# Two sets of spare rows for the scatters of a two-stage mixture-of-experts kernel

## Chip, core and metric

The kernel runs on 1 core of one Trainium2 chip. The metric is the device time of one execution in microseconds (us), lower is better; where several runs are given, the median counts.

## What is computed

A small vision and text model: an image tower of two linear-attention layers, then four residual blocks on 4 x 288 tokens of width 192: talking-heads attention, an encoder block whose feed-forward is a mixture of 8 experts with the best 2 chosen per token, single-head attention, and a second mixture of 8 experts with the best 1 per token. The change touches both mixtures. Cut to what matters:

```python
# first mixture (top 2)
logits = t @ gate_w.T + gate_b
top_val, top_idx = jax.lax.top_k(logits, TOPK)            # TOPK = 2
score = jax.nn.softmax(top_val, axis=-1)
cw = jnp.zeros((T, E), t.dtype).at[jnp.arange(T)[:, None], top_idx].add(score)
for e in range(E):                                         # E = 8
    he = jax.nn.gelu(t @ w1[e].T + b1[e], approximate=False)
    ye = he @ w2[e].T + b2[e]
    out = out + cw[:, e:e + 1] * ye
...
# second mixture (top 1)
expert_idx = jnp.argmax(probs, axis=-1)
h = jax.nn.silu(jnp.einsum('td,edf->etf', x, W1) + b1[:, None, :])
y = jnp.einsum('etf,efd->etd', h, W2) + b2[:, None, :]
```

## The kernel before

All in float32, one program per engine, ordered by semaphores written out by hand. Tokens number T = 1152. The kernel does not run every expert on every token. `route(s)` (s = 0 for the first mixture, 1 for the second) sorts the chosen (token, expert) pairs into tiles of 128 slots, each tile of one expert, and makes `slot_row[s]`: for each of the 128 lanes (partitions) of each tile the row of a table in HBM. There are `SLOTS` = 26 tiles in the first mixture and 16 in the second. A tile is seldom full, so a lane without a token gets a spare row instead: the table `tokens[s]` (input) and `results[s]` (output) have T x choices rows for tokens, then 128 spare rows, one per lane. `vec[:, V_SPARE + s]` holds each lane's spare row plus one (L1466). The spare rows of `tokens` are filled with zeros once at the very start by GpSimd (POOL): a memset of `zeros` (L1659) and four DMAs (L1664).

The work of a mixture, two tiles per step:

- POOL's queue (`mixture`, L1742 to L1774): `gather(n)` (L1753) is an indirect DMA that reads the 128 token rows of tile n into `xin`, `scatter(n)` (L1762) one that writes the 128 result rows from `yout[n % 2]` to `results`. The order is gather n+4, gather n+5, scatter n, scatter n+1. The gathers run four tiles ahead, so the last four scatters have none between them.
- TensorE (PE): turns of the gathered rows (L775, L776), the first product (L785, L795), the second (L822), after the loop the turning of the gates and the product with the second bias (L838, L844). ScalarE (ACT) applies the activation (L1064).
- VectorE (DVE): copies the expert's first weights (`place`, L1476), keeps the turned rows (L1490, L1493), copies the result of the second product from PSUM to `yout[p]` (`keep_out`, L1500), after the loop adds the bias product to `h` (L1519), then in `combine` adds the gathered back results to `h` (L1527), and goes on to the layer norm (L1113 and on).
- SyncE (SP): waits until all scatters have landed (L1873), then reads `results` back into `z` and `y` (L1877), then loads weights for the next mixture.

What sets the order around the change: two tiles scatter to the same spare row on each lane that is empty in both, so scatter n waits for the landing of scatter n-1, on the semaphores `st_y[s][0]` (even tiles) and `st_y[s][1]` (odd tiles):

```python
pool.wait_ge(ex_out[s], n + 3)                                   # yout written by DVE
if n:
    pool.wait_ge(st_y[s][(n - 1) % 2], 16 + 16 * ((n + 1) // 2)) # scatter n-1 landed
```

`keep_out` on DVE waits besides, before it overwrites `yout[p]`, for the landing of the scatter two tiles back (`dve.wait_ge(st_y[s][p], turn)`).

Elsewhere the change touches the start of DVE's part of the first of the four blocks (L1253 to L1257). There `lanes`, `wmix`, `lam_a` and `lam_b` are prepared after a layer norm and ahead of `keys_values`, whose copies (L1231, L1234) empty PE's banks; at the same time POOL adds a bias to all of `h` (L1696). At the very start of the program SP loads the image patches (L1799) and the convolution's weights (L1798) in parts, and PE multiplies them part by part (L410).

Of the kernel before, what the change touches and what calls it, by code (L numbers as in the profile page):

```python
# [13 lines left out]
ALU = mybir.AluOpType  # L14
# [20 lines left out]
T = B * N  # L35
# [23 lines left out]
CHOICES = [2, 1]  # L59
SLOTS = [(T * r + EX * 127) // 128 for r in CHOICES]  # L60
SLOTS = [s + s % 2 for s in SLOTS]
# [19 lines left out]
V_SPARE = V_F1 + L * NC4  # L81
# [19 lines left out]
def build(nc, a, out):  # L101
    with ExitStack() as ctx:
        def sb(name, shape, dt=F32):
            return ctx.enter_context(nc.sbuf_tensor(name, shape, dt))

        def sem(name):
            return ctx.enter_context(nc.semaphore(name))
# [7 lines left out]
        vec = sb("vec", [128, V_END])  # L115
# [70 lines left out]
        z = sb("z", [CP, TT, C])  # L186
# [48 lines left out]
        slot_f = slot_part[:, 3 * GMAX * (max(SLOTS) + 1):3 * GMAX * (max(SLOTS) + 1) + 3 * max(SLOTS)]\  # L235
# [5 lines left out]
        lane16 = sb("lane16", [CP, GMAX], BF16)  # L241
        lanes = sb("lanes", [CP, 128], BF16)
        slot_row = [sb(f"slot_row{i}", [128, SLOTS[i]], U32) for i in range(2)]
        eidf = sb("eidf", [1, max(SLOTS) + 2])
        eid = [sb(f"eid{i}", [1, max(SLOTS) + 2], U32) for i in range(2)]
        ms = sb("ms", [CP, 2 * B])
# [17 lines left out]
        qrec = sb("qrec", [128, 8, NH])  # L264


        ROWS = [T * r + 128 for r in CHOICES]
        tokens = [nc.dram_tensor(f"tokens{s}", (ROWS[s], C), F32).ap() for s in range(2)]
        results = [nc.dram_tensor(f"results{s}", (ROWS[s], C), F32).ap() for s in range(2)]

# [61 lines left out]
        gate_x = sem("gate_x")  # L332
        cw_ready = sem("cw_ready")
        zeros_ready = sem("zeros_ready")
        tokens_out = [sem(f"tokens_out{i}") for i in range(2)]
        in_slots = sem("in_slots")
        ld_w1 = [sem(f"ld_w1{i}") for i in range(2)]
# [758 lines left out]
        def _(dve):  # L1096
# [7 lines left out]
            def link(ins):  # L1104

                steps[0] += 1
                ins.then_inc(dve_step, 1)
                dve.wait_ge(dve_step, steps[0])
# [45 lines left out]
            for l in range(L):  # L1154
# [3 lines left out]
                for b in range(B):  # L1158
                    for p in range(2):
                        ps = take(("k", l, b, p))  # L1160
                        s = NC4 * b + 2 * p
# [89 lines left out]
            dve.wait_ge(ld_fused, LD_FUSED)  # L1251
            dve.wait_ge(fused_consts, 1)
            dve.tensor_scalar(lanes[:, :], consts[:, K_LO:K_LO + 128], 128.0, None, ALU.add)  # L1253
            dve.tensor_tensor(wmix[:, :], wmix[:, :], wdelta[:, :], ALU.mult).then_inc(wmix_ready, 1)
            dve.tensor_scalar(lam_a[:, :], lam[:, :], -2.0, 1.0, ALU.mult, ALU.add).then_inc(wmix_ready, 1)
            dve.tensor_scalar(lam_b[:, :], lam[:, :], 3.0, None, ALU.mult).then_inc(wmix_ready, 1)
# [136 lines left out]
            def route(s):  # L1393
# [16 lines left out]
                while d < r:  # L1410
# [52 lines left out]

                dve.scalar_tensor_tensor(out=slot_f[:, 1, 0:n], in0=slot_f[:, 1, 0:n], scalar=float(CP),
                                         in1=slot_f[:, 0, 0:n], op0=ALU.mult, op1=ALU.add)
                link(dve.tensor_scalar(slot_f[:, 2, 0:n], slot_f[:, 0, 0:n], 0.0, vec[:, V_SPARE + s:V_SPARE + s + 1],  # L1466
                                       ALU.is_equal, ALU.mult))
                dve.scalar_tensor_tensor(out=slot_row[s][:, :], in0=slot_f[:, 1, 0:n], scalar=-1.0,  # L1468
                                         in1=slot_f[:, 2, 0:n], op0=ALU.add, op1=ALU.add).then_inc(ex_out[s], 1)

# [179 lines left out]
        def _(pool):  # L1650
# [4 lines left out]
                               pattern=[[-1, 128]], channel_multiplier=1).then_inc(consts_ready, 1)  # L1655
            pool.wait_ge(consts_ready, 1)

            zeros = z[0:64, 0, :]
            pool.memset(zeros, 0.0).then_inc(zeros_ready, 1)  # L1659
            pool.wait_ge(zeros_ready, 1)  # L1660
            for s in range(2):
                for p in range(2):
                    r0 = ROWS[s] - 128 + 64 * p
                    pool.dma_start(tokens[s][r0:r0 + 64, :], zeros).then_inc(st_y[s][p], 16)  # L1664
            def power(n, tiles, rows):

                pool.wait_ge(ln_var, n + 1)
# [74 lines left out]
            def mixture(s):  # L1742
# [13 lines left out]

                def scatter(n):
                    pool.wait_ge(ex_out[s], n + 3)
                    if n:

                        pool.wait_ge(st_y[s][(n - 1) % 2], 16 + 16 * ((n + 1) // 2))
                    pool.indirect_dma_start(results[s],  # L1762
                                            bass.IndirectOffsetOnAxis(ap=slot_row[s][:, n:n + 1], axis=0),
                                            yout[n % 2], None).then_inc(st_y[s][n % 2], 16)
# [217 lines left out]
```

## Time and profile before

| | us |
|---|---|
| runs, median of 3 (lowest, highest) | 1046.11 (1042.27, 1048.22) |
| the profiled execution, its own time | 1041.38 |
| its span on the core | 1039.3 |
| PE busy in the span | 904.8 (87%) |
| DVE, ACT, POOL busy | 539.8, 419.2, 259.4 |

The span is the time between the first and last recorded instruction of the profiled execution. The chain of waits that ended last is followed back from the end and is by its shares 78% PE and 16% DVE. The first mixture's tiles run from about 701 us to 827 us, the second's from about 945 us to 1024 us.

### The profile page before, as it was taken

How to read it: one execution, taken by the hardware profiler on the slowest of the kernel's cores; microseconds unless marked ns; L12 is line 12 of the kernel's file. 1: busy time of each engine (PE TensorE's matmuls, PEld its weight loads, DVE VectorE, ACT ScalarE, POOL GpSimd, SP SyncE). 2: the span in 40 equal slices, each digit the busy share in tenths (PEclk: the TensorE clock that was granted, in tenths of full speed). 3: DMA queues.
4: the chain of work that ended last, by engine and by line, in shares of the span. 5: the costliest groups of instructions: out<-in, count | busy, mean ns of one | idle time of the engine just before them, and what ended most of it. 6: DMA issues, size and time to landing. Idle time of an engine off the chain costs nothing.

```text
span 1039.3 us, 20978 instructions
## 1 busy us (share of the span) xinstructions
PE 904.8 (87%) x7284; PEld 738.8 (71%) x7285; DVE 539.8 (52%) x1715; ACT 419.2 (40%) x1132; POOL 259.4 (25%) x388
## 2 busy tenths in 40 slices
PE   7688889879999999998799999737999907985996
PEld 3458759657888888887576666637999905784996
DVE  0496496474444646444455666674433374375333
ACT  0262553413553544543246666303555401411552
POOL 1100100242322323320323333104444211012431
PEclk9899899889999999999899999957999956976997
DMA  9700000020000000000000000192111091042112
GB/s 356 246 1 1 1 0 1 1 92 1 2 2 2 2 3 2 2 2 3 1 0 2 2 2 1 26 270 83 44 44 43 31 217 34 1 156 85 44 39 84
DMA packets 27996, 50.07 MB, mean 48 GB/s; under 512 B 4476, under 2 KB 21740, under 8 KB 27020
## 3 DMA queue, kind: packets, MB, share of 16 engines
q1 hardware_dynamic: 23756, 40.55, 13.3%
q0 software_dynamic: 4160, 8.46, 2.5%
q8 instruction: 50, 0.82, 0.3%
q14 instruction: 30, 0.25, 0.1%
HBM read 41.13 MB, written 7.86 MB: 47 GB/s over the span
## 4 chain that ended last, share of the span: by engine, by line
PE 78%; DVE 16%; issue 2%; DMA 2%; ACT 1%; POOL 0%; SPq 0%; ACTq 0%; DVEq 0%; POOLq 0%
PE bank L585 11%; PE bank L822 8%; PE bank L594 7%; PE bank L667 6%; PE bank L785 6%; PE bank L553 5%; PE bank L603 4%; PE bank L677 3%; PE bank L795 3%; PE bank L410 3%; PE bank L560 2%; PE bank L693 2%; DVE st L1113 2%; PE bank L470 2%; PE bank L444 2%
## 5 line engine op out<-in xcount | busy, mean ns | idle before, releaser
L585 PE MATMUL bank<-low,qg 96*120 96x288 f32 x464 | 133.4, 410 | 0.5 <-DVE low L1234 0.5
L1669 POOL TENSOR_TENSOR rstd<-ve,mhalf 96x3 f32<-96x3 f32 (+1 forms) x44 | 35.6, 810 | 325.6 <-DVE ve L1119 325.6
L1274 DVE TENSOR_REDUCE nm<-bank 120x1 f32<-120x288 f32 x116 | 53.1, 457 | 109.7 <-PE bank L585 108.2
L1705 POOL TENSOR_TENSOR qg<-low,wlT 96x240 f32<-96x240 f32 x116 | 68.9, 596 | 161.1 <-PE bank L585 143.6
L978 ACT ACTIVATE pt<-bank,nm 120x288 f32<-120x288 f32 x116 | 58.1, 501 | 108.3 <-DVE nm L1274 107.9
L594 PEld LDWEIGHTS bank<-wms,pt 121*96 121x96 f32 x696 | 84.9, 162 | 16.6 <-issue 0.6
L594 PE MATMUL bank<-wms,pt 121*96 121x120 f32 x696 | 90.1, 265 | 0.4 <-ACT big L989 0.4
L585 PEld LDWEIGHTS bank<-low,qg 96*120 96x120 f32 x464 | 76.7, 183 | 18.0 <-issue 2.1
L822 PE MATMUL bank<-low,big 128*128 x504 | 87.5, 329 | 0.7 <-ACT big L1064 0.7
L822 PEld LDWEIGHTS bank<-low,big 128*128 128x128 f32 x504 | 81.6, 189 | 3.8 <-issue 3.8
L667 PE MATMUL bank<-low,qg 96*126 96x288 f32 x224 | 75.8, 421 | 0.9 <-DVE low L1234 0.9
L1047 ACT ACTIVATE yT<-bank,nm 126x288 f32<-126x288 f32 x112 | 55.7, 500 | 46.1 <-DVE nm L1363 45.9
L1064 ACT ACT_TABLE_LOAD x21 | 26.9, 1283 | 113.5 <-PE bank L795 113.5
L1753 POOL DMA_INDIRECT big<-tokens,slot_row x42 | 46.3, 1103 | 99.6 <-DVE slot_row L1468 48.5
L1363 DVE TENSOR_REDUCE nm<-bank 126x1 f32<-126x288 f32 x112 | 50.4, 453 | 40.0 <-PE bank L667 39.7
L1476 DVE COPY low<-big 128x1152 f32 x42 | 31.9, 761 | 71.8 <-PE bank L785 68.7
L1064 ACT ACTIVATE big<-bank,low 128x128 f32<-128x128 f32 x252 | 67.9, 397 | 1.5 <-PE bank L785 1.1
L785 PE MATMUL bank<-big,low 128*128 128x128 f32 x504 | 67.4, 285 | 0.4 <-DVE big L1490 0.4
L1737 POOL TENSOR_TENSOR qg<-low,hmask 96x126 f32<-96x126 f32 x112 | 44.0, 394 | 92.7 <-PE bank L667 92.5
L785 PEld LDWEIGHTS bank<-big,low 128*128 128x128 f32 x504 | 62.3, 196 | 3.6 <-DVE big L1490 0.8
L1762 POOL DMA_INDIRECT results<-big,slot_row x42 | 41.6, 990 | 70.9 <-DMA results<-big,slot_row 43.3
L677 PEld LDWEIGHTS bank<-ident,yT 126*96 126x96 f32 x336 | 39.5, 126 | 21.4 <-ACT yT L1047 3.9
(234 smaller groups left out, 1682.0 us busy)
## 6 DMA issues: line engine op xcount, KB each, us to landing
low<-in_ew SPq DMA_DIRECT2D x16, 579.0 KB, 7.3
big<-in_patches SPq DMA_DIRECT2D x7, 1024.0 KB, 12.9
big<-in_ew SPq DMA_DIRECT2D x4, 1152.0 KB, 13.9
big<-in_ew SPq DMA_DIRECT2D x4, 768.0 KB, 19.4
tokens<-y SPq DMA_DIRECT2D x3, 864.0 KB, 17.5
z<-results SPq DMA_DIRECT2D x8, 216.0 KB, 3.9
low<-in_qkv_w SPq DMA_DIRECT2D x2, 768.0 KB, 10.6
big<-in_ew SPq DMA_DIRECT2D x4, 384.0 KB, 12.4
```

What stands on the lines that cost most here:

```text
L553: mm = pe.matmul(ps[0:CP, 0:N], w[:, k, C * j + CP * o:C * j + CP * o + CP], yT96[:, k, N * b:N * b + N], start=(k == 0), stop=(k == CK - 1))
L585: mm = pe.matmul(bank[v % 3][0:MR, 0:N], qg[v % 4][0:r, k, :], kT[0:r, k, N * b:N * b + N], start=(k == 0), stop=(k == CK - 1))
L594: mm = pe.matmul(bank[3 + v % 2][0:CP, MR * c:MR * c + MR], pt[v % 4][:, CP * c:CP * c + CP], wms[v % 4][:, :], start=True, stop=True)
L667: pe.matmul(bank[u % 3][0:HC * n, 0:N], qb[u % 4][:, 0:HC * n], kT[0:CP, o, N * b:N * b + N], start=True, stop=True).then_inc(mh_s, 1)
L677: mm = pe.transpose(bank[3 + u % 3][0:CP, HC * n * c:HC * n * (c + 1)], P_rows[u % 4][0:HC * n, CP * c:CP * c + CP], ident[0:HC * n, 0:HC ...
L785: mm = pe.matmul(half[p][q][:, f, :], w1s[p][:, 128 * (HH * q + f):128 * (HH * q + f) + 128], xsT[p][:, 1 - q, :], start=(first and f == 0 ...
L822: mm = pe.matmul(bank[6 + p][:, 0:C], hidS[p][:, f, :], w2all[:, bass.ds(e, 1), C * f:C * f + C], start=(f == 0), stop=(f == FC - 1))
L978: act.activation(pt[v % 4][0:MR, :], bank[v % 3][0:MR, 0:N], ACT.Exp, bias=nm[v % 4][0:MR, :], accum_out=sums[v % 4][0:MR, :]).then_inc(tk ...
L1047: act.activation(P_rows[u % 4][0:HC * n, :], bank[u % 3][0:HC * n, 0:N], ACT.Exp, bias=nm[u % 4][0:HC * n, :]).then_inc(mh_exp, 1)
L1064: ins = act.activation(hidS[p][:, f, :], bank[2 + 2 * p + q][:, 128 * (f % HH):128 * (f % HH) + 128], func, bias=w2all[:, bass.ds(e, 1), F ...
L1274: dve.tensor_reduce(nm[v % 4][0:MR, :], bank[v % 3][0:MR, 0:N], AX.X, ALU.max, negate=True)\
L1705: pool.tensor_tensor(qg[u][0:CP, :, :].rearrange("p k (h n) -> p k h n", h=H), qT[0:CP, :, n0:n0 + RT].unsqueeze(2).to_broadcast([CP, CK, ...
```

## The change

The spare rows are doubled: 256 after the token rows instead of 128. Even tiles use the first 128, odd tiles the second 128. A table `spare_row[s]` of the spare row (plus one) for each lane and tile takes the place of the one column of `vec`: POOL writes 0 and 128 alternately into it at the start, DVE adds the column of `vec` later, and `route` reads it as its in1. The zero fill of `tokens` covers 256 rows in four DMAs of 128 rows each. Scatter n waits for scatter n-2 instead of n-1.

```diff
+        spare_row = [sb(f"spare_row{i}", [128, SLOTS[i] // 2, 2]) for i in range(2)]
...
-        ROWS = [T * r + 128 for r in CHOICES]
+        ROWS = [T * r + 256 for r in CHOICES]
...
             dve.tensor_scalar(lanes[:, :], consts[:, K_LO:K_LO + 128], 128.0, None, ALU.add)
+            dve.wait_ge(spare_zeroed, 4)
+            for s in range(2):
+                dve.tensor_scalar(spare_row[s][:, :, :], spare_row[s][:, :, :], vec[:, V_SPARE + s:V_SPARE + s + 1], None,
+                                  ALU.add).then_inc(spare_ready, 1)
+            dve.wait_ge(spare_ready, 2)
...
-                link(dve.tensor_scalar(slot_f[:, 2, 0:n], slot_f[:, 0, 0:n], 0.0, vec[:, V_SPARE + s:V_SPARE + s + 1],
-                                       ALU.is_equal, ALU.mult))
+                link(dve.scalar_tensor_tensor(out=slot_f[:, 2, 0:n], in0=slot_f[:, 0, 0:n], scalar=0.0,
+                                              in1=spare_row[s].rearrange("p a b -> p (a b)"),
+                                              op0=ALU.is_equal, op1=ALU.mult))
...
-            zeros = z[0:64, 0, :]
+            zeros = z[0:64, 0:2, :].rearrange("p i c -> p (i c)")
...
-                    r0 = ROWS[s] - 128 + 64 * p
-                    pool.dma_start(tokens[s][r0:r0 + 64, :], zeros).then_inc(st_y[s][p], 16)
+                    r0 = ROWS[s] - 256 + 128 * p
+                    pool.dma_start(tokens[s][r0:r0 + 128, :].rearrange("(i p) c -> p i c", p=64), zeros.rearrange("p (i c) -> p i c", i=2))\
+                        .then_inc(st_y[s][p], 16)
+            for s in range(2):
+                for p in range(2):
+                    pool.memset(spare_row[s][:, :, p], 128.0 * p).then_inc(spare_zeroed, 1)
...
-                    if n:
-
-                        pool.wait_ge(st_y[s][(n - 1) % 2], 16 + 16 * ((n + 1) // 2))
+                    if n >= 2:
+
+                        pool.wait_ge(st_y[s][n % 2], 16 + 16 * (n // 2))
```

The order of the instructions on POOL's queue in the mixtures is the same; their waits are not. At the end of the first mixture, the last gathers and the last six scatters, before (`st_y00` is the semaphore of even, `st_y01` that of odd tiles):

```order
L1753 DMA big<-tokens,slot_row 128x192 [waits ex_tp0] x2
L1762 DMA results<-big,slot_row 2432x192 [waits st_y01,ex_out0]
L1762 DMA results<-big,slot_row 2432x192 [waits st_y00,ex_out0]
L1762 DMA results<-big,slot_row 2432x192 [waits st_y01,ex_out0]
L1762 DMA results<-big,slot_row 2432x192 [waits st_y00,ex_out0]
L1762 DMA results<-big,slot_row 2432x192 [waits st_y01,ex_out0]
L1762 DMA results<-big,slot_row 2432x192 [waits st_y00,ex_out0]
```

and with the change:

```order
L1766 DMA big<-tokens,slot_row 128x192 [waits ex_tp0] x2
L1775 DMA results<-big,slot_row 2560x192 [waits st_y00,ex_out0]
L1775 DMA results<-big,slot_row 2560x192 [waits st_y01,ex_out0]
L1775 DMA results<-big,slot_row 2560x192 [waits st_y00,ex_out0]
L1775 DMA results<-big,slot_row 2560x192 [waits st_y01,ex_out0]
L1775 DMA results<-big,slot_row 2560x192 [waits st_y00,ex_out0]
L1775 DMA results<-big,slot_row 2560x192 [waits st_y01,ex_out0]
```

The first scatter of each pair (even) waited for an odd one and now waits for an even one, the second the other way round. On DVE at the first block, before:

```order
L1253 TENSOR_SCALAR lanes<-consts 96x128 [waits fused_consts,ld_fused]
L1254 TENSOR_TENSOR wmix<-wmix,wdelta 121x120
L1255 TENSOR_SCALAR lam_a<-lam 128x3
L1256 TENSOR_SCALAR lam_b<-lam 128x3
L1231 COPY low<-bank 96x288 [waits mm_dve,wmix_ready]
```

and with the change:

```order
L1256 TENSOR_SCALAR lanes<-consts 96x128 [waits fused_consts,ld_fused]
L1259 TENSOR_SCALAR spare_row<-spare_row,vec 128x26 [waits spare_zeroed]
L1259 TENSOR_SCALAR spare_row<-spare_row,vec 128x16
L1262 TENSOR_TENSOR wmix<-wmix,wdelta 121x120 [waits spare_ready]
L1263 TENSOR_SCALAR lam_a<-lam 128x3
L1264 TENSOR_SCALAR lam_b<-lam 128x3
L1234 COPY low<-bank 96x288 [waits mm_dve,wmix_ready]
```

Two instructions come in, and `wmix` waits for both.

## Rows read from the trace of the kernel before

**Rows 1.** Stretches: start:end, length, busy of each engine, granted clock, DMA share, GB/s.

```profile
750.00:800.00 50.00, 50.00 (x417) 47.83 (x416) 20.64 (x48) 24.55 (x73) 24.91 (x23) 1.00 0.14 43
950.00:1000.00 50.00, 50.00 (x417) 47.71 (x417) 16.98 (x47) 24.32 (x68) 21.67 (x22) 0.95 0.13 42
```

**Rows 2.** Waits of POOL, 640 to 1040 us: total us, times, longest us.

```profile
POOL results L1762 <- DMA results<-big,slot_row: 43.3, 20, 2.7
```

**Rows 3.** Timeline, one step of the first mixture: start, length, engine, line, [idle before].

```profile
787.62 0.75 DVE L1476 COPY low<-big 128x1152 f32 x1
787.86 1.34 POOL L1753 DMA_INDIRECT big<-tokens,slot_row  x1 [0.30 <-issue]
...
790.66 0.36 DVE L1500 COPY big<-bank 128x192 f32<-128x192 f32 x1 [1.50 <-PE bank L822]
...
792.63 0.99 POOL L1762 DMA_INDIRECT results<-big,slot_row  x1 [2.12 <-DMA results<-big,slot_row]
...
794.58 0.76 DVE L1476 COPY low<-big 128x1152 f32 x1 [3.56 <-PE bank L785]
```

**Rows 4.** Timeline, end of the first mixture.

```profile
826.47 0.36 DVE L1500 COPY big<-bank 128x192 f32<-128x192 f32 x1 [1.60 <-PE bank L822]
...
828.57 3.92 DVE L1519 TENSOR_TENSOR h<-h,bank 96x192 f32<-96x192 f32 x12 [1.74 <-PE bank L844]
828.85 0.97 POOL L1762 DMA_INDIRECT results<-big,slot_row  x1 [2.73 <-DMA results<-big,slot_row]
```

**Rows 5.** The chain that ended last, 815 to 850 us: start, us, what.

```profile
824.88 0.27 issue
825.15 2.95 DMA results<-big,slot_row
...
828.85 2.33 DMA results<-big,slot_row
...
832.02 3.62 DMA y<-results
...
835.75 1.08 DVE h L1527 x3
```

**Rows 6.** DMA issues of 805.6 to 807 us, a gather behind another: us to landing.

```profile
big<-tokens,slot_row POOLq DMA_INDIRECT x1, 3.0
```

**Rows 7.** Timeline, end of the second mixture.

```profile
1023.88 0.36 DVE L1500 COPY big<-bank 128x192 f32<-128x192 f32 x1 [1.60 <-PE bank L822]
...
1025.81 0.97 POOL L1762 DMA_INDIRECT results<-big,slot_row  x1 [2.29 <-DMA results<-big,slot_row]
1025.97 1.34 DVE L1519 TENSOR_TENSOR h<-h,bank 96x192 f32<-96x192 f32 x4 [1.74 <-PE bank L844]
...
1028.24 1.85 SPq L1877 DMA_DIRECT2D z<-results  x4
...
1032.47 4.04 DVE L1527 SCALAR_TENSOR_TENSOR h<-z,s12b,h 96x192 f32<-96x192 f32 x12
```

**Rows 8.** DMA issues, 1012 to 1040 us: KB each, us to landing.

```profile
z<-results SPq DMA_DIRECT2D x4, 216.0 KB, 3.7
```

**Rows 9.** Queues, 2 to 11 us: packets, MB, share of 16 engines.

```profile
q0 software_dynamic: 128, 0.20, 5.8%
```

**Rows 10.** Timeline of weight loads, 9.5 to 12 us.

```profile
11.08 0.30 PEld L410 LDWEIGHTS bank<-big,low 128*128 128x128 f32 x2 [0.78 <-DMA big<-in_patches]
```

**Rows 11.** Timeline of POOL and DVE ahead of the first attention.

```profile
220.77 5.11 POOL L1696 TENSOR_TENSOR h<-h,row 96x2304 f32<-96x2304 f32 x1 [2.43 <-DVE y L1129]
220.87 5.04 DVE L1255 TENSOR_SCALAR lam_a<-lam 128x3 f32<-128x3 f32 x1
...
226.46 0.45 DVE L1231 COPY low<-bank 96x288 f32<-96x288 f32 x1 [0.48 <-PE bank L553]
```

**Rows 12.** Stretches in the bias products of the first and second mixture, columns as in rows 1.

```profile
831.00:832.00 1.00, 1.00 (x7) 0.77 (x5) 1.00 (x4) 0.00 (x0) 0.00 (x0) 1.00 0.00 0
1028.00:1030.00 2.00, 2.00 (x8) 1.71 (x7) 1.05 (x3) 0.00 (x0) 0.00 (x0) 0.50 0.31 91
```

More of the change, by code:

```diff
@@ L334, in build @@
         zeros_ready = sem("zeros_ready")
+        spare_zeroed = sem("spare_zeroed")
+        spare_ready = sem("spare_ready")
         tokens_out = [sem(f"tokens_out{i}") for i in range(2)]
```

## The prediction

> **What bounds the kernel now.** I began with where the wait that the change loosens stands. In POOL's waits between 640 and 1040 us the scatter's wait for the scatter before it is large, 43.3 us in 20 pieces [rows 2]. That number invites a forecast of 4%. So the next view is the stretches of 50 us in the middle of each mixture: PE is busy 50.00 of 50 us in both, in the first at the full clock, and POOL 24.91 and 21.67 [rows 1]. A wait of POOL can cost nothing there unless PE waits for POOL's scatters, and PE doesn't. One step of the timeline shows who does: DVE empties the second tile's result at 790.66, POOL sends that scatter only at 792.63, after 2.12 us of waiting for the scatter before, and nobody needs it before DVE fills the same `yout` one step later [rows 3]. That leaves the ends of the two mixtures, where SP waits until the last scatter has landed before it reads the results back.
>
> End of the first mixture: the chain that ended last goes DVE's copy, scatter 24 (landed after 2.95 us), scatter 25 (sent at 828.85, landed after 2.33 us), reading back of `y` (3.62 us), DVE's `combine` at 835.75 [rows 5]. DVE had copied tile 25 by 826.47 + 0.36 = 826.83, and POOL still waited 2.73 us for the landing of scatter 24 [rows 4]. This wait is on the path.
>
> End of the second mixture: the same scatter leaves at 1025.81, but DVE starts `combine` at 1032.47, right after its last addition of a bias product; these began at 1025.97 and are paced by PE. The read-back was issued from 1028.24 on [rows 7] and takes 3.7 us [rows 8], so it had landed at about 1031.9. There the scatter is off the path by some 0.5 us already, and stays so if it leaves earlier.
>
> **The change part by part**
>
> *Scatter 25 of the first mixture.* After the change it waits for scatter 23, which had landed long before (DVE itself has waited for it before it filled `yout[1]`), so only DVE's copy holds it. From the end of the copy of tile 24 to its scatter passed 0.27 us [rows 5]; 826.83 + 0.27 = 827.10. POOL is free by then, as scatter 24 takes it from 825.15 for 0.97 to 1.0 us. It left at 828.85 before, so it leaves 1.75 us earlier. Two indirect DMAs are now in flight. A lone scatter lands in 2.33 us; the nearest row with two in flight is a gather sent right behind another, which took 3.0 us [rows 6]. I take 2.33, as scatter 24 is already 1.95 us old when 25 leaves and the landing at 829.43 comes 1.3 us after the first one's. If it took 3.0, the gain would be 1.08. **Term: -1.75 us** (bounds -1.1 and -1.75). What is late next: DVE's additions of the bias product end at 828.57 + 3.92 = 832.49 [rows 4], and `combine` would start at 834.00. So they don't catch up, and the gain is kept. Behind `combine` is a chain of DVE, POOL and PE work that starts by that much earlier; SP's weight loads for the second mixture stand behind the read-back on its queue and move along with it.
>
> *Scatter 15 of the second mixture.* It leaves at 1023.88 + 0.36 + 0.27 = 1024.51 instead of 1025.81, 1.30 us earlier, under cover of PE's bias product. **Term: 0.** If the cover were gone, see the rivals.
>
> *All other scatters.* In the steps the second scatter moves from 792.63 to about 791.3, into a stretch in which DVE does nothing until its weight copy at 794.58 [rows 3]. The row shows what would happen otherwise: the second gather ran beside a weight copy and took POOL 1.34 us, against 0.99 for others. The Trainium skill, "SBUF — State Buffer", section "SBUF: two separate sides", says that DVE and GpSimd take a pair of ports in turns and that the loser stands still for a whole instruction, descriptor writing of GpSimd included. By row and rule alike the earlier scatter meets no such copy. Term: 0.
>
> *Zero fill.* Each of the four DMAs at the start doubles from 48 to 96 KB, 0.20 MB more. This is beside the convolution's loads, and PE waits there for one of them: 0.78 us at 11.08 us [rows 10]. Up to then every engine of the DMA is busy, and the four old ones took 5.8% of 16 engines over 9 us, 0.52 us [rows 9]. Twice the rows are twice the work: 0.52 us more ahead of that part of the patches, if all of it is served before, 0 if none, and 1.04 if the second half costs double. Whatever delays that part moves all of PE's product and everything behind it. I take **+0.52 us**, since the old ones all fell into this stretch. The Trainium skill, "DMA: Bandwidth & Descriptors", section "Queues, rings and completion order", has each engine take turns between its queues packet by packet; so the zero fill gets its turns although SP's queue is full, and the whole term falls ahead of the patches, against the lower end of 0. POOL's longer memset and four small ones end long before its first norm; no term.
>
> *DVE ahead of the first attention.* Two more `tensor_scalar` and a wait, in a place where DVE has been caught: `lam_a`, three elements per lane, took 5.04 us, from 220.87 until POOL's 5.11 us addition ended [rows 11]. Of the two new instructions the second should be caught in place of `lam_a`, and `wmix` and both `lam` come after POOL's end at 225.88. With about 0.2 us for each small instruction and 0.27 for `wmix` that is 226.5 to 226.9, where DVE's first copy of the keys started at 226.46 after 0.48 us of idling [rows 11]. So the copies start up to 0.45 us late. Covered: PE fills its eight banks in turn, so it needs the first of these back only eight claims later, and the lateness is hidden if one claim lasts over 0.06 us. The skill's same section on the ports would price a DVE that has lost its turn at POOL's whole instruction, 5.11 us; but that price is already paid by `lam_a`, and it isn't paid twice. Term: 0, bound +0.45.
>
> *Route.* One small instruction of two tensors in place of one with a column, twice: 0.
>
> **Sum:** -1.75 + 0.52 = -1.23 us on the profiled execution, 1041.38 to 1040.15. The median of the runs shown is 1046.11, 4.7 us above that execution; carried over, 1046.11 - 1.23 = 1044.9 us. What a measurement of this kernel can tell from no change is about 0.5%, 5.2 us: this forecast is "no change that can be told", with the sign to the good.
>
> **The rivals**
>
> *Slower: the second scatter lands no earlier.* Both scatters write 96 KB to HBM through the same queue; if the second's landing takes 2.33 + 1.75 = 4.1 us, the gain is gone and the zero fill is left: +0.52, 1046.6 us. From 3.56 us of landing on (2.33 + 1.23) the change is a loss. For it: the gather behind a gather took longer, 3.0 us, as did scatter 24, 2.95 [rows 5, 6]. Against: none of these comes near 3.56, and the engines are idle at that time.
>
> *More: the end of the second mixture counts too.* PE's bias product there ran the additions from 1025.97 to 1032.45 [rows 7], 6.48 us, against 3.92 us in the first mixture. The granted clock was 1.00 of 2.4 GHz in the first place and 0.50, 1.2 GHz, in the second [rows 12]. If the clock stays up in the second place, the additions end at 1029.9, and the read-back decides: issued 1.30 us earlier, at 1026.94, and landed 3.7 us later, 1030.6 [rows 7, 8]. `combine` starts 1.8 us earlier than in the profiled execution: -3.0 in all, 1043.1 us. In the opposite case, the lower clock in the first place, the additions end at 828.57 + 6.48 = 835.05, 1.05 us past 834.00, and the sum shrinks to -0.2, 1045.9 us. Against both: nothing in the change acts on the clock.
>
> *Much more: the wait binds inside the steps.* The 43.3 us of [rows 2] would come off: 1003 us. PE at 50.00 of 50 says no [rows 1].
>
> *The change doesn't do what it says.* Scatter 25 would still be held, by a wait on DVE's side or by POOL: that is the first rival's time, 1046.6.
>
> **Numbers.** The forecast as worked has 0.65, the second scatter landing no earlier 0.12 (with the change not taking hold), the clock of the bias products 0.15 (both ways), the wait inside the steps 0.02; 0.06 is left for something that no row shows, either way. The cases that are likely lie between 1043.1 and 1046.6; the terms' bounds (+0.67 for the landing, +0.52 and +0.45) stay within that or reach 1046.5. The runs themselves spread from 1042.27 to 1048.22, and a median of a few moves by 2 to 3 us. Together: 1041.0 to 1048.0. Faster by over 0.5% needs the steps' gain, or the clock case with the runs' spread: 0.08. Slower by over 0.5% needs something unseen or the spread on top of the first rival: 0.04. Within 0.5%: 0.88.
>
> **What would show it.** In the timeline after: scatter 25 within 0.3 us of the end of DVE's copy, 2.0 to 2.3 us behind scatter 24, landing in 2.3 to 3.0 us; `combine` of the first mixture 7.2 us after that copy's end rather than 8.92. POOL's wait of scatter for scatter gone, about 0 from 43.3. PE still 50 of 50 in the steps, and no step shorter. The first PE wait for patches some 0.5 us later than 11.08. DVE's `lam_a` short, and one of the new instructions about 5 us. The forecast is wrong if the steps get shorter, if the second scatter takes over 3.56 us to land, or if PE stands still after 226 us.

## The result, and the profile after

| | before | change |
|---|---|---|
| median of 14 runs each, us | 1043.13 | 1036.26 |
| lowest, highest | 1039.17, 1048.22 | 1035.37, 1038.33 |
| the profiled execution | 1041.38 | 1037.56 |
| its span | 1039.3 | 1035.7 |
| PE, DVE, ACT, POOL busy in it | 904.8, 539.8, 419.2, 259.4 | 901.5, 539.7, 418.4, 259.4 |

The ratio is 0.9944, interval 0.9923 to 0.9966: 0.56% faster, about 5.8 us, with a sign that is certain and a size that straddles the 0.5% bound; the forecast had given a gain of over 0.5% a chance of 0.08. (The two medians by themselves are 6.9 us apart.) The median lies 8.6 us below the 1044.9 forecast and 4.7 us below the lower end of the range. Of the 8.6 us, 3.0 are the anchor: the three runs shown had a median of 1046.11, all fourteen have 1043.13. The times of before fall into two groups, seven of 1039.17 to 1042.27 (median 1039.8) and seven of 1043.99 to 1048.22 (median 1047.5); the change has only the first kind. (Of the kernel before's 35 runs in the third batch below, two that took 1592.55 and 1138.24 us, at mean clocks of 0.55 and 0.80, are not counted.)

**POOL's wait.** In its waits from 640 to 1040 us the scatter's wait for another scatter [rows 2] has no row any more. What is left is waiting for DVE's copy:

```profile
POOL big L1766 <- PE bank L779: 65.1, 19, 5.7
...
POOL results L1775 <- DVE big L1509: 47.1, 41, 6.1
```

**The steps.** The stretches [rows 1] answer as before, PE 50.00 of 50 in both, so those 43.3 us were worth nothing there:

```profile
750.00:800.00 50.00, 50.00 (x420) 47.87 (x419) 20.44 (x47) 25.86 (x78) 24.05 (x23) 1.00 0.13 41
950.00:1000.00 50.00, 50.00 (x427) 47.79 (x427) 16.62 (x44) 25.39 (x74) 21.01 (x21) 0.97 0.14 44
```

**End of the first mixture.** The chain that ended last (start, us, what) goes straight from DVE's copy to the last scatter; scatter 24 isn't in it any more [rows 5]. `combine` starts 7.10 us after the copy's end at 828.18, where it was 8.92:

```profile
827.82 0.37 DVE big L1509
828.18 0.27 issue
828.45 2.33 DMA results<-big,slot_row
...
831.63 3.55 DMA y<-results
...
835.28 1.08 DVE h L1536 x3
```

**End of the second mixture.** The timeline that answers to [rows 7]:

```profile
1022.39 0.36 DVE L1509 COPY big<-bank 128x192 f32<-128x192 f32 x1 [1.60 <-PE bank L825]
...
1023.03 0.97 POOL L1775 DMA_INDIRECT results<-big,slot_row  x1 [0.99 <-DVE big L1509]
...
1023.89 4.14 PE L847 MATMUL bank<-b,cwT 8*96 8x192 f32 x24
1024.49 3.92 DVE L1528 TENSOR_TENSOR h<-h,bank 96x192 f32<-96x192 f32 x12 [1.74 <-PE bank L847]
1025.45 1.86 SPq L1890 DMA_DIRECT2D z<-results  x4
1028.45 4.06 DVE L1536 SCALAR_TENSOR_TENSOR h<-z,s12b,h 96x192 f32<-96x192 f32 x12
```

PE's bias product took 4.14 us; before it was 6.67 us in the same place. DVE's additions ended at 1028.41, and `combine` followed at once, 5.70 us after the copy's end instead of 8.23. The early scatter left at 1023.03 and the read-back, issued from 1025.45, held nobody up. This is the case of the rival "More", the clock staying up (there with `combine` 1.8 us earlier, here with 2.5).

**The start.** The queue of the zero fill, 2 to 11 us, moved 0.39 MB in place of 0.20 [rows 9], and PE's first longer wait for patches is at 11.66 instead of 11.08 [rows 10]:

```profile
q0 software_dynamic: 185, 0.39, 11.0%
```

```profile
11.66 0.30 PEld L413 LDWEIGHTS bank<-big,low 128*128 128x128 f32 x2 [0.85 <-DMA big<-in_patches]
```

The queue's share of 9 us grew from 0.52 to 0.99 us, and ACT's first pass after the convolution started 0.58 us later (36.48, 35.90 before).

**DVE ahead of the first attention.** The timeline that answers to [rows 11]:

```profile
221.97 5.18 DVE L1259 TENSOR_SCALAR spare_row<-spare_row,vec 128x26 f32<-128x26 f32 x2
227.19 0.28 DVE L1262 TENSOR_TENSOR wmix<-wmix,wdelta 121x120 f32<-121x120 f32 x1
227.39 0.16 DVE L1263 TENSOR_SCALAR lam_a<-lam 128x3 f32<-128x3 f32 x1
...
227.76 0.45 DVE L1234 COPY low<-bank 96x288 f32<-96x288 f32 x1
```

```profile
222.07 5.05 POOL L1709 TENSOR_TENSOR h<-h,row 96x2304 f32<-96x2304 f32 x1 [2.43 <-DVE y L1132]
```

`lam_a` takes 0.16 us and the new instructions together 5.18, next to POOL's addition of 5.05. Of the two new ones the first took 0.23 us; the second, which began within 0.1 us behind POOL's addition, took 5.04 and ended with it (227.15 and 227.12), as forecast. The trace agrees with the rule that the prediction took from "SBUF — State Buffer" in the Trainium skill, section "SBUF: two separate sides" (the loser of the shared ports stands still for the other's instruction): one instruction pays, and the ones behind it are short.

**The ledger of the two spans, -3.6 us.** Each entry is the difference of the distance between two events that stand in both timelines.

| stretch | before | change | difference |
|---|---|---|---|
| start to the end of tile 25's copy | 826.83 | 828.18 | +1.35 |
| to `combine` of the first mixture | 8.92 | 7.10 | -1.82 |
| to the first gather of the second | 109.45 | 108.64 | -0.81 |
| to the end of tile 15's copy | 79.04 | 78.83 | -0.21 |
| to `combine` of the second mixture | 8.23 | 5.70 | -2.53 |
| to the end | 6.83 | 7.25 | +0.42 |

Two things don't fit the forecast: -2.53 in a place that it had at 0, and a measured ratio that is larger than the whole ledger. Two other entries are not the change's own. The +1.35 stands almost whole at the first copy of the keys already (227.76 against 226.46 us), and this start lies between 224.39 and 229.21 in the 14 profiles of this study, 224.54 to 226.46 for programs that are the kernel before up to there. The -0.81 is one of two values: from `combine` to the first gather of the second mixture pass 108.5 to 109.1 us in seven profiles and 109.4 to 109.5 in the other seven, and the kernel with the old wait has both (108.66 in before_filler), the change too (109.39 in change_again).

### The profile page after: what moved, and what is told of

The parts are those of the page before. It is cut to its first block, busy times and chain, and to the rows that moved or that the text cites. A ratio compares the mean times of both kernels' runs of the same rounds, so it can differ in the third digit from the quotient of the medians.

```text
span 1035.7 us, 20982 instructions
## 1 busy us (share of the span) xinstructions
PE 901.5 (87%) x7284; PEld 737.0 (71%) x7285; DVE 539.7 (52%) x1717; ACT 418.4 (40%) x1132; POOL 259.4 (25%) x392
## 4 chain that ended last, share of the span: by engine, by line
PE 78%; DVE 16%; issue 2%; DMA 2%; ACT 1%; POOL 0%; SPq 0%; ACTq 0%; DVEq 0%; POOLq 0%
PE bank L588 11%; PE bank L825 8%; PE bank L597 7%; PE bank L670 6%; PE bank L788 6%; PE bank L556 5%; PE bank L606 4%; PE bank L680 3%; PE bank L798 3%; PE bank L413 3%; PE bank L563 2%; PE bank L696 2%; DVE st L1116 2%; PE bank L473 2%; PE bank L447 2%
## 5 line engine op out<-in xcount | busy, mean ns | idle before, releaser
L981 ACT ACTIVATE pt<-bank,nm 120x288 f32<-120x288 f32 x116 | 58.0, 500 | 108.5 <-DVE nm L1282 108.1
L680 PE MATMUL bank<-ident,yT 126*96 126x126 f32 x336 | 54.1, 269 | 0.4 <-ACT yT L1050 0.3
```

What stands on the lines that cost most here:

```text
L680: mm = pe.transpose(bank[3 + u % 3][0:CP, HC * n * c:HC * n * (c + 1)], P_rows[u % 4][0:HC * n, CP * c:CP * c + CP], ident[0:HC * n, 0:HC ...
L981: act.activation(pt[v % 4][0:MR, :], bank[v % 3][0:MR, 0:N], ACT.Exp, bias=nm[v % 4][0:MR, :], accum_out=sums[v % 4][0:MR, :]).then_inc(tk ...
```

## The experiments

The twelve kernels ran in three batches, each on one chip with 35 runs of the kernel before, 12 of each kernel. The theories were: the forecast's (one scatter on the path), the second mixture's end (its clock), the zero fill, and a chance that sits outside the change altogether.

### First batch: which part of the change

Here the kernel before had 1045.64 us (median of 35).

**The kernel before again (null_before),** unchanged, as the measure of chance.

> The kernel before, unchanged. Every theory: ratio 1.000. It gives a second profile of it and the granted clock of each of its runs. Theory 'clock' (part of the 5.8 us comes from where TensorE's clock falls and rises, and the kernel before falls now on the good side, now on the bad): its runs spread over 8 us again, the slow ones with a mean clock some 0.005 lower. Theory 'scatter' (all comes from scatters that leave earlier): runs within 3 us, equal clock.

Measured: 1047.41 us, 1.0021 (0.9987 to 1.0054).

**The old wait in both mixtures (old_wait),** with the doubled tables and the zero fill kept:

```diff
-                    if n >= 2:
-
-                        pool.wait_ge(st_y[s][n % 2], 16 + 16 * (n // 2))
+                    if n:
+                        pool.wait_ge(st_y[s][(n - 1) % 2], 16 + 16 * ((n + 1) // 2))
```

> The change with all but its wait: 256 spare rows, doubled zero fill, the new instructions, but scatter n waits for scatter n-1 again. Theory 'scatter': the gain is gone and the start-up's 0.6 us are left, ratio 1.0005 to 1.002. Theory 'clock by the start' (the later start of everything puts the clock's falls elsewhere): most of the gain stays, 0.995 to 0.998. In the profile combine of the first mixture starts 8.9 us after the end of DVE's copy.

Measured: 1047.76 us, 1.0029 (1.0000 to 1.0058). `combine` of the first mixture starts 8.34 us after the copy's end, not the 8.9 expected.

**The old wait in the second mixture alone (old_wait_second):**

```diff
-                    if n >= 2:
+                    if n and s == 1:
+                        pool.wait_ge(st_y[s][(n - 1) % 2], 16 + 16 * ((n + 1) // 2))
+                    elif n >= 2:
```

> The change with the old wait in the second mixture alone. By my prediction that wait is off the path: as fast as the change, 0.994 to 0.996. If the second mixture's last scatter matters (the additions end before the read-back now), 1.3 us slower than the change: 0.9955 to 0.9975.

Measured: 1045.74 us, 1.0004 (0.9971 to 1.0037).

**The zero fill late (late_zero),** behind POOL's first four norms, some 43 us into the program (the last lines stand behind a norm, in POOL's loop over them):

```diff
-                    r0 = ROWS[s] - 256 + 128 * p
-                    pool.dma_start(tokens[s][r0:r0 + 128, :].rearrange("(i p) c -> p i c", p=64), zeros.rearrange("p (i c) -> p i c", i=2))\
-                        .then_inc(st_y[s][p], 16)
...
+                if n == 0:
+                    for s in range(2):
+                        for p in range(2):
+                            r0 = ROWS[s] - 256 + 128 * p
+                            pool.dma_start(tokens[s][r0:r0 + 128, :].rearrange("(i p) c -> p i c", p=64), zeros.rearrange("p (i c) -> p i c", i=2))\
+                                .then_inc(st_y[s][p], 16)
```

> The change with its zero fill issued by POOL after the first four norms, at about 43 us, behind the convolution's loads. Start-up term right: PE's product ends about 1.0 us earlier than in the change (the whole zero fill of 0.99 us is off its path), and the time is 0.6 to 1.2 us below the change's, ratio 0.993 to 0.994. If the zero fill costs nothing at the start: as the change, 0.9944. If the clock's place decides: anything within 3 us of it.

Measured: 1046.66 us, 1.0005 (0.9967 to 1.0043). ACT's first pass after the convolution starts at 36.17 us, 0.3 us before the change's 36.48, where about 1.0 was expected.

By these medians nothing is worth anything, since the change with its zero fill moved, which has both of its waits, is no faster than the kernel before. The profiles say otherwise, stage by stage. With the old wait the chain at the end of the first mixture has both scatters in it, and `combine` comes 8.34 us after the copy's end ...

```profile
828.48 2.32 DMA results<-big,slot_row
...
831.55 2.33 DMA results<-big,slot_row
...
834.73 3.67 DMA y<-results
...
838.50 1.08 DVE h L1536 x3
```

... whereas the change, late_zero and old_wait_second have 7.10, 6.77 and 6.83. Not all of this is the wait: in old_wait's profile the clock was low in the first mixture's bias product (6.68 us), and in such executions the new wait has 7.98 and 8.11 us too (change_filler and zero_more below). With the clock up there the old wait has 8.28 in null_before (product 4.21 us) and 8.11 in old_wait_2 (4.14 us), which is the change but for its waits, against 6.77 to 7.10 with the new one. And the unchanged kernel in this batch shows the second mixture's end with the clock up for most of the bias product (5.14 us):

```profile
1023.77 5.14 PE L844 MATMUL bank<-b,cwT 8*96 8x192 f32 x24
...
1024.55 0.97 POOL L1762 DMA_INDIRECT results<-big,slot_row  x1 [2.62 <-DMA results<-big,slot_row]
...
1030.08 4.04 DVE L1527 SCALAR_TENSOR_TENSOR h<-z,s12b,h 96x192 f32<-96x192 f32 x12 [0.78 <-DMA z<-results]
```

DVE waits 0.78 us for the read-back: the last scatter, held until 1024.55, is on the path. With the old wait and the product at full clock all through (old_wait_second) the wait is 1.62 us:

```profile
1030.96 4.04 DVE L1528 TENSOR_TENSOR h<-h,bank 96x192 f32<-96x192 f32 x12 [1.74 <-PE bank L847]
1036.62 3.71 DVE L1536 SCALAR_TENSOR_TENSOR h<-z,s12b,h 96x192 f32<-96x192 f32 x11 [1.62 <-DMA z<-results]
```

So with the old wait the clock gives only a part of what it could there: DVE's additions are done and the read-back isn't.

What hides this in the medians is the share of each kernel's runs whose mean granted clock is below 0.912. Those take mostly 1045 to 1050 us, the others 1037 to 1043. In this batch they were 19 of 35 (before), 8 of 12, 10 of 12, 10 of 12 and 8 of 12. The profiles of the two kinds differ in two places, the start and the end of the first attention. At the start the same 16 matmuls of L553 take 5.37 us in null_before and 7.05 in null_2 (the same program, from the third batch):

```profile
221.95 5.37 PE L553 MATMUL bank<-yT,wqkv 96*96 96x288 f32 x16
```

```profile
219.87 7.05 PE L553 MATMUL bank<-yT,wqkv 96*96 96x288 f32 x16
```

Both begin at the granted clock 0.50; it is 1.00 from 225 us on in null_before, 3.0 us into the product, and from 226 us on in null_2, 6.1 us into it. At the end of the attention, stretches of 6 us of null_before and then of null_2, columns as in rows 1:

```profile
486.00:492.00 6.00, 4.47 (x141) 3.84 (x133) 1.90 (x7) 0.00 (x0) 0.00 (x0) 1.00 0.01 3
492.00:498.00 6.00, 3.62 (x84) 2.84 (x82) 2.50 (x11) 0.00 (x0) 0.00 (x0) 0.97 0.01 3
```

```profile
486.00:492.00 6.00, 5.03 (x124) 4.70 (x119) 0.78 (x3) 0.00 (x0) 0.00 (x0) 0.50 0.01 3
492.00:498.00 6.00, 5.46 (x44) 3.86 (x40) 1.48 (x5) 0.00 (x0) 0.00 (x0) 0.50 0.00 0
```

In the second the clock is down to 1.2 GHz from 486 us on, in a place where PE's work isn't overlapped. The same 72 matmuls of L603 in the two chains that ended last, null_before and then null_2:

```profile
488.28 1.75 PE bank L603 x72
```

```profile
489.21 3.23 PE bank L603 x72
```

From the first copy of the keys (L1231) to the first matmul of the next turning (L535) pass 276.24 us when the clock falls late and 282.01 when it falls early. Counted from the turning ahead of the copy, with the start of the attention in it, it is 284.6 us in nine of the 14 profiles (mean clocks from 0.912 up) and 291.9 in five (null_2, old_wait_second, late_zero, old_wait_first, change_3; 0.907 to 0.909). The late rise and the early fall always come together, and they make 7.3 of the 8 us between the groups. So the kind of an execution shows by 226 us, ahead of the place at 486 us and far ahead of the first scatter, behind 701 us.

### Second batch: the waits apart, and the clock's fall taken out

The kernel before had 1040.61 us; 3 of its 35 runs were of the low-clock kind.

**The change again (change_again).**

> The change, unchanged, again. The trace of two runs so far differs by 8 us in one place: at the end of the first attention TensorE's clock falls at 488 us in some executions and at 498 in others, on either side of work that the change does not touch. Theory 'clock, by chance' (each execution falls on one side or the other, whatever the scatters do): this time some of its runs are at 1043 to 1050 us, and the ratio lies between 0.996 and 1.001. Theory 'the change holds the clock up': all runs at 1035 to 1038.5 again, 0.9925 to 0.995.

Measured: 1038.18 us, 0.9979 (0.9958 to 1.0001).

**The old wait in the first mixture alone (old_wait_first):** the diff of old_wait_second with `s == 0`.

> The change with the old wait in the first mixture alone. By my term for scatter 25 it is 1.8 us slower than the change, side by side among the executions in which the clock falls late. In its profile: scatter 25 some 3.7 us behind scatter 24, combine 8.9 us after DVE's copy.

Measured: 1041.22 us, 1.0008 (0.9987 to 1.0029). Its profile has the old 8.19 us at the end of the first mixture and 5.71 us at the end of the second. The second place owes nothing to the first mixture's wait.

**Filler matmuls,** the identity times weights that are in place anyway, into a bank whose contents nobody needs any more, in PE's gaps at the end of the last image of the first attention; a wait for ACT's last exponential comes in with them, so that the bank is free; once on the kernel before (before_filler), once on the change (change_filler):

```diff
+            FILL = {("u", 2): 1, ("z", 2): 2, ("w", 0): 1, ("w", 1): 2, ("p", 1): 1, ("p", 2): 2}
...
+                    pe.matmul(bank[0][0:CP, 0:C], ident[:, 0:CP], wproj[:, 0, :], start=True, stop=True)
...
+                if v == NV + AHEAD:
+                    pe.wait_ge(tk_exp, NV)
...
+                        fill(FILL.get((stage, i), 0))
...
+            fill(12)
             pe.wait_ge(tp_added, NT * B)
```

> The kernel before, with matmuls of constants that nobody reads in TensorE's gaps of the last image of the first attention, about 480 to 502 us, and none elsewhere; the result is the same. Theory 'clock, by chance': the fall at 488 us is gone, no run is over 1043 us, and the median is 3 to 8 us lower, ratio 0.992 to 0.997. If the spread has another cause, the same two groups of runs stay.

Measured: 1039.72 us, 0.9987 (0.9966 to 1.0008), not the 0.992 to 0.997 expected. The clock is up through the place, in the profile and, by their mean clocks, in all 12 runs:

```profile
486.00:492.00 6.00, 5.62 (x146) 4.77 (x147) 1.69 (x6) 0.00 (x0) 0.00 (x0) 1.00 0.01 3
492.00:498.00 6.00, 5.96 (x61) 5.50 (x50) 3.08 (x14) 0.00 (x0) 0.85 (x1) 1.00 0.00 0
```

> The change with the same filler. Theory 'clock, by chance': all runs in one group, 1 to 1.5 us below before_filler, since the change's own terms are -1.8 and +0.6 us. Theory 'the change holds the clock up': as the change alone, 0.992 to 0.995, and no gain over it.

Measured: 1041.06 us, 0.9999 (0.9981 to 1.0017), 2.9 us above the change without filler. All but one run (1043.34 us, mean clock 0.911) are of the high-clock kind. It was expected 1 to 1.5 us below before_filler and is 1.3 above it. Its profile shows the clock down in the first mixture's bias product, and `combine` 7.98 us after the copy; but so do three profiles without filler. From turning to turning both fillers' profiles have the 284.6 us of the late kind, as without filler. That the filler removes the early kind is not shown: only 3 of 35 runs of the kernel before were of it on this chip, and it shows at 226 us already, ahead of the first filler. So a filler is no better version.

The change's own profile in this batch (change_again) has the low clock in the second mixture's bias product:

```profile
1023.15 6.55 PE L847 MATMUL bank<-b,cwT 8*96 8x192 f32 x24
...
1029.74 0.35 DVE L1528 TENSOR_TENSOR h<-h,bank 96x192 f32<-96x192 f32 x1 [0.29 <-PE bank L847]
1030.12 2.06 DVE L1536 SCALAR_TENSOR_TENSOR h<-z,s12b,h 96x192 f32<-96x192 f32 x6
```

`combine` comes 8.10 us after the copy, as in the kernel before with the low clock there (8.23) and old_wait_2 (8.17): here the new wait is worth nothing. That is the picture which the forecast drew, and it holds for such executions only.

### Third batch: repeats, and the zero fill doubled again

The kernel before had 1041.86 us (33 runs); 14 of them had a mean clock below 0.912.

**The change, a third time (change_3).**

> The change, unchanged, a third time, beside the kernel before and old_wait_2 on one chip. Theory 'terms plus chance': in every group of runs it lies 2 to 3 us below the kernel before, -1.3 us for scatter 25, -1.5 us for the second mixture's end, +0.3 us for the start; and the share of its runs over 1043 us is that of the others. Theory 'the change holds the clock up': no run of it over 1043 us while the others have some.

Measured: 1040.23 us, 0.9988 (0.9956 to 1.0019), 4 of 12 low.

**The kernel before, unchanged (null_2).**

> The kernel before, unchanged, again. Ratio 1.000 within its interval. From the end of DVE's copy of tile 25 to combine 8.2 to 8.4 us (8.92 in the execution that the prediction was made on, which would then be the odd one), at the second mixture's end 7.2 to 7.5 us from the copy to combine where the clock is up.

Measured: 1041.68 us, 0.9993 (0.9961 to 1.0026), 3 of 12 low.

**The change with the old wait in both (old_wait_2),** the diff of old_wait.

> The change with the old wait in both mixtures, a second time: 2 to 3 us slower than change_3 in the same group of runs, and 0.3 us slower than the kernel before. 8.2 to 8.4 us from DVE's copy to combine in the first mixture, 7.2 to 7.5 in the second with the clock up.

Measured: 1041.49 us, 1.0003 (0.9979 to 1.0028), 3 of 12 low.

**More zeros (zero_more):** the change and six more DMAs of 96 KB of zeros, to a table that nobody reads, behind the four:

```diff
+        more = nc.dram_tensor("more", (768, C), F32).ap()
...
+            for k in range(3):
+                for c in range(2):
+                    pool.dma_start(more[256 * k + 128 * c:256 * k + 128 * c + 128, :].rearrange("(i p) c -> p i c", p=64), zeros.rearrange("p (i c) -> p i c", i=2))\
+                        .then_inc(more_out, 16)
```

DVE waits for their landing in the first block, behind its first copies of the keys.

> The change with six more DMAs of zeros of 96 KB each right behind its four, to rows that nobody reads (0.59 MB on top of 0.39 MB). The start-up term in a larger dose: at 0.47 us for each 0.2 MB it is 1.4 us if all of it gets ahead of the patches' third part, and 0.4 us if only the first fifth does. In the profile PE's wait for patches grows from 0.85 us and ACT's first pass starts at 36.8 to 38 us instead of 36.4. If the zero fill costs nothing: 36.2 to 36.6.

Measured: 1040.22 us, 0.9981 (0.9946 to 1.0016), 3 of 12 low. ACT's first pass starts at 37.57 us instead of 36.36, the mean of the eight other profiles with the doubled fill:

```profile
37.57 1.27 ACT L911 ACTIVATE low<-bank,vec 128x512 f32<-128x512 f32 x2
```

That is 1.2 us for 0.59 MB, 0.41 us for the 0.20 MB of the change: zeros do stand ahead of the patches. That agrees with the rule that the prediction took from "DMA: Bandwidth & Descriptors" in the Trainium skill, section "Queues, rings and completion order" (each DMA engine takes turns between its queues), as does the share of 11.0% above. In the medians, though, 1.2 us more at the start didn't show.

Its profile is also the rival's "opposite case", the low clock in the first mixture's bias product. In its chain that ended last the scatters are gone, and PE's product and DVE's last addition stand ahead of `combine`:

```profile
832.30 6.49 PE bank L849 x24
...
838.82 0.36 DVE h L1531
...
839.20 1.08 DVE h L1539 x3
```

## Where the prediction was right and where it failed

**Right:** the steps. PE stayed at 50.00 of 50, and 43.3 us of waiting went away for nothing. Right too: what is late next at the end of the first mixture, DVE's part (`lam_a` short, one new instruction of 5 us), and that neither `keep_out` nor POOL holds scatter 25 in place of the wait. The first copy of the keys came right behind the small instructions, its 0.48 us of idling gone; PE didn't notice, as the 284.6 us from its turning ahead of them to the next are the same in both kernels.

**The first rival fell.** Sent 1.96 us behind scatter 24, scatter 25 lands in 2.33 us, far from 3.56. The two overlap for 0.4 us only, so this says little about scatters sent at once.

**Scatter 25, "Term: -1.75": right mechanism, mis-sized.** In the profile that the term came from, scatter 24 landed after 2.95 us [rows 5] and the two were 3.70 us apart. That was the odd one out: the six other profiles with the old wait there have 3.07 to 3.33 us, and 1.96 with the new. From the copy's end to `combine` the seven have 8.25 us on average (the four with the clock up in the bias product 8.30); with the new wait and the clock up five have 6.91. **The term is -1.3 us with the clock up.** With the clock low in that bias product (6.42 and 6.55 us, in change_filler and zero_more) `combine` comes at 8.0 and 8.1 us, and hardly anything of it is left.

**Scatter 15, "Term: 0": the step that failed.** "There the scatter is off the path by some 0.5 us already" is true of the profiled execution, whose clock fell in the bias product [rows 12], and was taken for the kernel's habit. The profiles, by the length of PE's bias product (24 matmuls):

| new wait there: product, us | copy to `combine` | old wait there: product, us | copy to `combine` | DVE's wait for the read-back |
|---|---|---|---|---|
| 4.14 (change) | 5.70 | 4.14 (before_filler) | 6.72 | 1.06 |
| 4.14 (old_wait_first) | 5.71 | 4.25 (old_wait_second) | 7.39 | 1.62 |
| 4.14 (late_zero) | 5.80 | 5.09 (old_wait) | 7.22 | 0.61 |
| 4.19 (change_3) | 5.75 | 5.14 (null_before) | 7.44 | 0.78 |
| 4.21 (zero_more) | 5.87 | 6.38 (null_2) | 7.94 | 0 |
| 4.76 (change_filler) | 6.32 | 6.61 (old_wait_2) | 8.17 | 0 |
| 6.55 (change_again) | 8.10 | 6.67 (before) | 8.23 | 0 |

With the new wait the distance from the copy to `combine` is the product's length plus 1.55 to 1.66 us, at every length. With the old one it is so in the three profiles from 6.38 us on; below, the read-back of the late scatter decides. **The term is 0 with the clock low, and -0.6 to -1.6 us otherwise**, at an equal product: a mean of -0.6 over the seven profiles of the old wait. The rival priced it, but had it hang on the clock rising between before and after, and dismissed that as "nothing in the change acts on the clock". It needs no such thing: the clock varies from one execution to the next of either kernel, and the change gains the average over them. The ledger's -2.53 is both together, the wait and a clock that stood higher in that execution.

**Zero fill, +0.52: right mechanism, a little large.** ACT's first pass starts at 35.90 to 36.33 in the four profiles with 48 KB fills (mean 36.09), at 36.20 to 36.61 in the eight with 96 KB (mean 36.36), and at 36.17 with the fill late. **+0.3 us**, by means of two ranges that overlap; zero_more's 1.2 us show the effect clear of them.

**The sum** is -1.3 - 1.3 + 0.3 = -2.3 us for an execution with the clock up in both bias products (the second 1.3 being the mean of 1.06 and 1.62), +0.3 with it low in both, and over the mixed lot that the profiles show (the first product's clock was up in 9 of 14) -1.3 x 9/14 - 0.6 + 0.3 = -1.1 us. So the forecast's sum of -1.23 is near this average by luck: its terms are each wrong for most executions, and the errors cancel. The runs of the high-clock group agree in size: 1038.0 against 1040.3 in the second batch, -2.3, and 1038.5 against 1040.3 in the third, -1.8, where the same program differed from itself by 0.9 (null_2, 1041.2). The same group of old_wait_2, the change but for its waits, has 1040.3 in the third batch: put back the waits, and the gain over the kernel before is gone. In the first comparison, parted by time as above, it is 1036.3 against 1039.8, -3.6. Two kernels don't fit, see below.

**The rest, some 3.3 of the 6.9 us between the two medians,** is the slower group: half of the runs of before in the first comparison and none of the change's. By their times these seven are of the low-clock kind; their clocks were not recorded. The kind shows by 226 us, ahead of all that the waits touch, and programs with the change's tables and zero fill, whatever their wait, had it about as often as the kernel before on the same chip: 20 of 24 (old_wait, old_wait_second) against 19 of 35 and 8 of 12; 3 of 24 (change_again, old_wait_first) against 3 of 35; 7 of 24 (change_3, old_wait_2) against 14 of 33 and 3 of 12. So the cause lies outside of the waits, and the later batches give no sign that the change lowers this share; these counts couldn't tell a small effect of it.

**The anchor and the range failed** with "carried over, 1046.11 - 1.23": a median of three runs, two of which were of the slower group, was taken as the kernel's, and "a median of a few moves by 2 to 3 us" had no room for a share of half against none, which moves it by over 3.

**Open:** why the distance from `combine` to the end is 0.1 to 0.4 us longer in every kernel with a new wait (6.94 to 7.24 us against 6.81 to 6.86); what makes the high-clock runs of the first comparison differ by 3.6 us where the terms give up to 2.3; why old_wait_first, which keeps the new wait in the second mixture, is no faster in its high-clock runs than the kernel before (1040.3 both, where its terms give up to -1.0), and change_filler slower than before_filler; what decides by 226 us which kind an execution is, and why the slower kind was 19 of 35 runs on one chip and 3 of 35 on another. The first comparison's seven of 14 against none is itself uneven for chance: about 1 in 170, if both kernels had the same share. The later batches speak for chance, but they don't explain it.

## What to carry to other kernels

Before a wait is costed at nothing because something else covers it, look at what sets the length of the cover: here it was PE at the low clock, in that execution. Cost the edit with the cover at either length, and forecast the average.

Look at the list of run times before the median. Two groups 8 us apart make the median of 12 runs a draw between them, and then stages of the profile (copy to `combine`, in several executions) tell what a change of 2 us is worth, where the median of 12 runs gave 1.0005 for a kernel with both new waits.

## What the runs showed of the hardware

- The granted clock was up again by 3.0 or 6.1 us into one product of PE at about 220 us, and fell at about 498 or about 486 us, in two executions of the same program (null_before, null_2). Two programs that are identical up to there differed in the same way on the same chip (old_wait_2, change_3). In all 14 profiles the late rise and the early fall came together; the first attention was 7.3 us longer with them, and such runs some 8 us longer in all.
- Filling PE's gaps kept the granted clock at 1.00 from 486 to 498 us and left the attention's 284.6 us as they were; the changed kernel had 1041.06 us with the filler and 1038.18 without.
- Two scatters of 96 KB, 1.96 us apart, don't slow each other: 2.33 us to landing, the same as alone, with 0.4 us of overlap.
- A DVE instruction of three elements per lane took 5.04 us beside POOL's addition of 5.11 us. With two new ones ahead of it, the second of these took 5.04 us and the small one 0.16.
